# Eight row buffers instead of five in an expert stage, with two steps moved to other places in the order

### Which function is being tuned?

```python
x = x + attn(layernorm(x), W)                     # (16, 512, 128)
macro = sigmoid(xf @ macro_w)                     # 4 groups, the best one is kept
micro = sigmoid(einsum('td,gde->tge', xf, micro_w))  # 2 experts in each group
gate = silu(einsum('td,edf->tef', xf, gate_w))    # F = 256
up   = einsum('td,edf->tef', xf, up_w)
x = x + einsum('te,tef,efd->td', w, gate * up, down_w)
```

### What does the change do?

The rings of `rowin` and `outb` get eight buffers each. On VectorE `normalise(s + 2)` stands at the end of the slot, behind the second `hide`, and no longer ahead of `finish`. The row transposes of the last batch and their copy by ScalarE move from the tail of slot 0 to the tail of slot 1, with the waits that guard the shared bank.

```diff
-    R2 = 5
+    R2 = 8
@@ ScalarE, tail
-                if s == 0:
+                if s == 1:
                     copy_x2T(n15)
@@ VectorE, step2
                 if slot_live(s, -1):
                     lower_rows(s + 1)
-                if slot_live(s, -2):
-                    normalise(s + 2)
                 if slot_live(s, 1):
                     finish(s - 1)
                 if slot_live(s, 0):
                     hide(s, 1)
+                if slot_live(s, -2):
+                    normalise(s + 2)
@@ TensorE, transpose_x2
                 if n.off == B - 1:
-                    pe.wait_ge(yl_done, 2)
+                    pe.wait_ge(yl_done, 3)
@@ TensorE, transpose_rows
-                if n.off == 2:
+                if n.off == 3:
                     pe.wait_ge(x2T_done, B)
@@ TensorE, tail
-                if s == 0:
+                if s == 1:
                     transpose_x2(n15)
-                if s == 1:
                     positions(n14)
```

### Where does the old version spend its time?

How to read it: one execution, slowest core, us unless ns; L and a number is a source line. 1 busy time by engine, 2 the same in 40 slices (tenths; PEclk the granted TensorE clock), 3 DMA queues, 4 the chain that set the end, 5 groups by cost and what they waited for, 6 DMA issues and landing times.

```text
span 401.8 us, 8696 instructions
## 1 busy us (share of the span) xinstructions
PE 350.3 (87%) x2514; PEld 298.3 (74%) x2514; DVE 276.7 (69%) x1321; ACT 188.6 (47%) x481; POOL 251.0 (62%) x273
## 2 busy tenths in 40 slices
PE   5889999999999999777898989898979979998830
PEld 4567677677777777667898988887969879998830
DVE  3768998999999889848667676554545556646620
ACT  3688788788778876542252232222312232322200
POOL 5466788888888877772737776553636546566330
PEclk9999999999999999998899999998989999999995
DMA  8774652222222110480246463665627662562000
GB/s 203 231 258 167 201 184 82 81 82 82 81 86 76 56 55 30 129 326 14 56 174 230 165 232 120 235 209 157 233 62 249 240 230 78 180 220 56 25 16 0
DMA packets 43375, 56.18 MB, mean 140 GB/s; under 512 B 6328, under 2 KB 37689, under 8 KB 39745
## 3 DMA queue, kind: packets, MB, share of 16 engines
q0 software_dynamic: 9328, 33.84, 24.0%
q1 hardware_dynamic: 33184, 21.58, 17.8%
q10 hardware_dynamic: 816, 0.20, 0.3%
HBM read 53.31 MB, written 14.21 MB: 168 GB/s over the span
## 4 chain that ended last, share of the span: by engine, by line
PE 52%; DMA 13%; issue 10%; DVE 10%; POOL 6%; ACT 3%; SPq 2%; POOLq 0%; DVEq 0%; ACTq 0%
PE bank L1479 10%; PE bank L1309 6%; DMA rowin<-sorted_rows 6%; PE bank L1289 6%; DMA out_dram<-outb,rowin 4%; PE bank L1456 4%; PE bank L1457 4%; PE bank L1458 4%; PE bank L1301 3%; PE bank L1376 3%; POOL sorted_rows L445 3%; PE bank L1359 3%; PE bank L1337 2%; DVE hid L1177 2%; DMA sorted_rows<-row,place 2%
## 5 line engine op out<-in xcount | busy, mean ns | idle before, releaser
L515 POOL DMA_INDIRECT out_dram<-outb,rowin x70 | 69.5, 994 | 85.1 <-DVE outb L1189 66.9
L651 ACT ACTIVATE act_g<-bank 128x512 f32<-128x512 f32 x70 | 42.0, 599 | 129.5 <-PE bank L1458 129.5
L1479 PE MATMUL bank<-wd,hid 128*128 x560 | 75.2, 290 | 18.0 <-DVE hid L1177 14.7
L1479 PEld LDWEIGHTS bank<-wd,hid 128*128 128x128 f32 x560 | 69.1, 201 | 24.5 <-issue 24.5
L1456 PE MATMUL bank<-yh,wst 128*128 128x256 f32 x280 | 83.3, 298 | 0.2 <-issue 0.2
L1457 PE MATMUL bank<-yh,wst 128*128 128x256 f32 x280 | 79.6, 284 | 0.0
L1458 PE MATMUL bank<-yl,wst 128*128 128x256 f32 x280 | 79.5, 284 | 0.0
L445 POOL DMA_INDIRECT sorted_rows<-row,place x64 | 63.5, 992 | 17.8 <-issue 17.2
L1177 DVE TENSOR_TENSOR hid<-act_g,bank 128x512 f32<-128x512 f32 x70 | 47.4, 684 | 24.4 <-ACT act_g L651 12.2
L1456 PEld LDWEIGHTS bank<-yh,wst 128*128 128x128 f32 x280 | 54.0, 193 | 0.4 <-issue 0.4
L1457 PEld LDWEIGHTS bank<-yh,wst 128*128 128x128 f32 x280 | 53.9, 192 | 0.0
(11 more groups left out here) (169 smaller groups left out, 657.6 us busy)
## 6 DMA issues: line engine op xcount, KB each, us to landing
rowin<-sorted_rows SPq DMA_DIRECT2D x35, 136.0 KB, 3.7
xin<-in_L_attn_x_dram SPq DMA_DIRECT2D x16, 256.0 KB, 2.9
xres<-in_L_attn_x_dram SPq DMA_DIRECT2D x16, 256.0 KB
split_weights<-wst SPq DMA_DIRECT2D x4, 1024.0 KB, 5.2
out_dram<-outb,rowin POOLq DMA_INDIRECT x70, 2.7
wgu<-in_L_ffn_gate_w_dram SPq DMA_DIRECT2D x4, 256.0 KB, 4.0
wgu<-in_L_ffn_up_w_dram SPq DMA_DIRECT2D x4, 256.0 KB, 4.3
wd<-in_L_ffn_down_w_dram SPq DMA_DIRECT2D x4, 256.0 KB, 5.0
```

The costliest lines, as they stand in the source:

```text
L515: nc.gpsimd.indirect_dma_start(out=out_d.rearrange("b s d -> (b s) d"), out_offset=bass.IndirectOffsetOnAxis(ap=rowin[s.buf][:, i, TOKEN:T ...
L651: nc.scalar.activation(act_g[h][:, :], ps_g[h][:, :], ACT.Silu).then_inc(silu_done, 1)
L1479: last = nc.tensor.matmul(ps_out[i][:, e * D:(e + 1) * D], hid[n.off % 2][e][:, (c % 2) * PAIR + i * P:(c % 2) * PAIR + (i + 1) * P], wd[: ...
```

### How fast was the old version?

| what | before |
|---|---|
| time, median of 3 (lowest to highest) | 398.24 us (398.18 to 401.17) |
| profiled execution: own time, span | 403.63 us, 401.8 us |
| granted TensorE clock, mean of the span | 0.971 |
| busy: TensorE, VectorE, ScalarE, GpSimd | 87%, 69%, 47%, 62% |
| chain that ended last: TensorE, DMA, issue, VectorE | 52%, 13%, 10%, 10% |
| in that chain: row loads, output stores | 6%, 4% |

### What did the forecast say?

The prediction took TensorE's own work, 5.05 us a slot, to bound the expert stage once row-load waits were gone. From 398.2 us it took 14 for those waits and 2 for the later transposes: 382.2 us, range 377 to 389.

### Did it help?

Change in run time: +0.53%.

The changed kernel takes 401.8 us (median of 14 runs, 400.93 to 404.5), the kernel before 399.78 us (397.96 to 401.64) in the runs beside it. The ratio is 1.0053, with a 95% interval of 1.0028 to 1.0078: half a per cent slower. The profiled execution took 401.74 us, with a span of 400.0 us and a granted clock of 0.973; that of the kernel before took 403.63 us, above its median.

What follows compares the result with a forecast made beforehand.

Steps and rivals of the forecast that it cites:

- Five buffers cost about 14 us: Expert stage, 245 to 332 us: five buffers cost 15 us in waits for row loads, 14 of them counted as gone.
- With normalise last, the product and the second hide no longer wait behind it: VectorE's slot in the expert stage: moving normalise last takes the row-load wait off the path, within the 14 us.
- Added work: none: Whole change: no work added, only three more row loads at the start; no time counted.
- either part takes the wait for rows off the path: Expert stage: eight buffers and normalise last both take the row-load wait off the path; 14 of 15 us gone.
- The later transposes of the last batch were worth 2 us: TensorE's 4.0 us wait for yl: later transposes remove it, but most stays as VectorE is late; 2 us counted.
- The way to the other side: Early loads delay the scatter at the start, GpSimd sets the sending pace; about 399 us; within 1% was given 0.06.
- the 399 us given for this case: Forecast time if early loads delay the scatter and GpSimd sets the pace, so loads move but slots don't.

### Why was the prediction wrong?

The main cause: the change did two things at once, and one took away what the other would have gained. Eight buffers alone took the kernel to 383.7 us (0.9608 of the kernel before, interval 0.9527 to 0.969). Moving normalise behind the second hide made a slot 5.71 us long where TensorE's own work is 5.05 us; putting normalise back, with all else of the change kept, took the changed kernel from 401.8 to 383.95 us. The forecast was 382.2 us, close to what the kernel takes without that move.

- **Five buffers cost about 14 us: right.** The forecast read this from the stretch of 245 to 332 us, in which 14.3 slots took 87 us where 72 would do. The larger ring alone gained about 16 us by the medians (399.78 - 383.7), and VectorE's 42.7 us of waiting for rows went to none. By the traces of the two kernels (executions of 403.63 and 382.37 us) the 14 slots from the eleventh down product on (245.97 to 331.84 us in the kernel before) take 85.9 us with five buffers and 72.8 us with eight; the rest of the gain lies in slots outside that stretch, from which nothing was counted. That 14 and 2 us add up to the 16 us of the ring alone is in part luck, as the 2 us were not seen (below).
- **"With normalise last, the product and the second hide no longer wait behind it": the step that failed.** The forecast asked what normalise holds up on VectorE, and put the cost of the move at nothing ("Added work: none"). It did not ask who waits for normalise's result. TensorE does, in the row transposes, and these stand ahead of the down product in its order. With normalise behind the second hide, the way from one down product to the next leads through the gate product, Silu, the second hide, yn (0.62 us), the transposes and a register load (0.86 us from the transposes' start to the down product), 5.72 us in all. In its old place yn was ready 3.3 us before the transposes came (321.56 and 324.86 us in the run with normalise put back), so it was in no loop.
- **The move did not add to the buffers' gain but took their place.** With normalise last and five buffers the kernel took 402.65 us, with eight 401.8 us (ratios of 1.0071 and 1.0053 to the kernel before, with overlapping intervals). The forecast was right that either part takes the wait for rows off the path: VectorE's wait for rows was gone with five buffers as well. It took TensorE's own 5.05 us as the length of a slot once that wait was gone, and did not work out whether the new order made a longer way than that. Whether five buffers would also do with normalise last and slots of 5.05 us was not run.
- **The register load counts as much as normalise.** Either alone undone brings the time back: loading the group's number ahead of the transposes, with normalise still last, gave 382.37 us and slots of 5.06 us. The load itself takes 301 ns and 151 ns of register work on TensorE's sequencer. With normalise put back, the transposes need not wait, and the load of one slot begins at 324.4 us, ahead of them (324.86) and while the products before them are still at work; in the changed kernel it begins at 326.5 us, just behind the start of transposes that waited for yn (326.42), and is exposed. The Trainium skill, "Perfetto Trace Analysis", section "Sequencer Loop", says that a sequencer pushes engine instructions into a queue and carries out control instructions itself. The trace agrees: the load shows on TensorE's sequencer (301 ns) and ran beside queued products at 324.4 us. That it did not start while the transposes waited in the changed kernel is what the trace adds; there TensorE stands idle for 0.41 us before the down product, under "issue".
- **The later transposes of the last batch were worth 2 us: not seen.** They did end TensorE's wait of 4.0 us for yl, but the kernels with eight buffers and normalise in its old place took 383.95 us with them and 383.7 us without. In those two the third down product began 14.6 and 12.8 us after the first, so what was saved ahead of the first slot was spent by the third. With four runs each and intervals of about 0.8% (3 us) either way, a gain of 2 us is not ruled out.
- **The way to the other side was named wrongly.** It was to be the early loads delaying the scatter, and GpSimd's pace of sending. VectorE's wait for the scatter was 4.2 us before and 3.3 us after; in the changed kernel GpSimd still waited 64.2 us for outb, and with eight buffers alone the same GpSimd work went through in slots of 5.05 us. That the 399 us given for this case lie near the measured time is chance.

A gap that repeats in every slot can mislead here. The Trainium skill, "Perfetto Trace Analysis", section "Optimization Strategy", says that consistent bubbles can mean that there are too few buffers. In this case the measurement differs: the uneven gaps of the kernel before were the buffers', and the even one, about 0.4 us ahead of the down products, came with eight buffers and with five alike (12.0 and 12.8 us in all) as long as normalise stood last.

### What carries over to other kernels?

When a step is moved back on its engine, follow its result to the engine that reads it, and write down the loop from one slot's product to the next with the new place in it: if that sum (here 5.72 us) is above the bound engine's own work (5.05 us), the move sets the pace. Here the slots of uneven length (5.03 to 8.55 us) came from too few buffers, and the slots of one even length above TensorE's own work came from a loop through several engines, which more buffers did not shorten. A register load that stands behind a wait in such a loop is worth moving ahead of it, as here (401.8 to 382.37 us).

### What was not expected of the hardware?

A register load on TensorE of 301 ns, with 151 ns of register work, cost nothing where the transposes ahead of it had no wait (slots of 5.04 us with normalise put back). With the wait for yn in front of it, the load began only when the transposes did, and 0.86 us passed from their start to the down product; with the load moved ahead of them, 0.28 us remained. No engine's busy time shows it: in the list of TensorE's waits it is found only as 12.0 us of "issue".
